# A two-layer graph network on 8192 nodes: who adds the sums of layer 0, and who prepares the first rows of the adjacency matrix

## The edit

It has two parts.

The sums of layer 0. The norm gives `h/2` instead of `h` (the factor is in `inverse_root`), so that masks of 2.0 times the parts need no further factor. TensorE opens every block's sum with one product of twice the identity and the parts of `h/2`, which adds `h` itself. VectorE then adds the three parts straight from PSUM with one reduction per block (`add_parts`), and adds `x` with one instruction per turn (`add_x`). ScalarE's copy and all of GpSimd's additions of layer 0 are gone. The load of the rows of `x` moves from step 6 of a turn to step 2 of the next, behind the store of the finished rows.

The first turn. For r = 1 to 5 of turn 0, ScalarE maps the loaded numbers with the sign of (a - 1) instead of VectorE's clamp (`compare`), and the constant at the evacuation becomes 0x5555 for these, which gives the same words. The first four halves are packed ahead of the turn instead of one. VectorE's clamps of these steps are gone, and `compare(1)` to `compare(5)` stand between ScalarE's steps of the first layer norm.

```diff
@@ -97,6 +97,7 @@
         bias_b = sb("bias_b", [P, D], F32)
         flag = sb("flag", [P, 1], I32)
+        minus_one = sb("minus_one", [P, 1], F32)
         d_abs = sb("d_abs", [P, 2], F32)
@@ -116,9 +117,10 @@
         mask0 = region(44 * KB, 8 * KB, U8).rearrange("p (s t i) -> p s t i", s=2, t=HALF)
         h_parts = region(52 * KB, 24 * KB, BF16).rearrange("p (t c d) -> p t c d", t=T, c=3)
-        TWOS = 0xAAAA
-        l0_sum = region(76 * KB, 6 * D * 4, F32).rearrange("p (s c d) -> p s c d", s=2, c=3)
+        TWOS, ONES = 0xAAAA, 0x5555
+        l0_sum = region(76 * KB, SUP * D * 4, F32).rearrange("p (b d) -> p b d", b=SUP)
         SD = SUP * D * 4
+        twice = region(77 * KB, P * 2, BF16)
@@ -197,20 +199,21 @@
                 self.wait(self.eng, self.sem, self.n)
-        def inverse_root(link, inv, var, t):
+        def inverse_root(link, inv, var, t, share=1.0):
             link(nc.vector.reciprocal(inv, inv))
             link(nc.vector.tensor_tensor(t, inv, inv, ALU.mult))
             link(nc.vector.tensor_tensor(t, t, var, ALU.mult))
-            link(nc.vector.tensor_scalar(t, t, -0.5, 1.5, ALU.mult, ALU.add))
+            link(nc.vector.tensor_scalar(t, t, -0.5 * share, 1.5 * share, ALU.mult, ALU.add))
             link(nc.vector.tensor_tensor(inv, inv, t, ALU.mult))
         x_in = [sem("x_in0"), sem("x_in1")]
         adj_landed = [sem(f"adj_landed{k}") for k in range(4)]
         clamped, packed, evacuated = sem("clamped"), sem("packed"), sem("evacuated")
+        first_clamped, compared = sem("first_clamped"), sem("compared")
         unpacked, multiplied, kept = sem("unpacked"), sem("multiplied"), sem("kept")
-        sum_copied, sum_added = sem("sum_copied"), sem("sum_added")
+        summed, x1_ready = sem("summed"), sem("x1_ready")
         consts_ready, v_chain, p_chain = sem("consts_ready"), sem("v_chain"), sem("p_chain")
@@ -256,6 +259,18 @@
         SIGN_AT, SPREAD_AT, SPLIT_AT = ((5, 6), (0, 1)), (0, 4), (1, 5)
         MULTIPLY_AT, COPY_AT = ((2, 3), (6, 7)), (3, 7)
+        COMPARED, PACKED = range(1, 6), 4
+        def in_early(turn, r):
+            return first(turn) and r <= COMPARED[-1]
+        def wait_early(eng, r, q):
+            if r == 0:
+                eng.wait_ge(first_clamped, q + 1)
+            else:
+                eng.wait_ge(compared, 2 * (r - 1) + q + 1)
@@ -373,7 +388,11 @@
                     for m in range(4 * NB):
-                        sp.wait_ge(clamped, done(turn * (4 * NB) + m + 1 - 4))
+                        if first(turn):
+                            if m >= 4:
+                                wait_early(sp, m // 2 - 2, m % 2)
+                        else:
+                            sp.wait_ge(clamped, done(turn * (4 * NB) + m + 1 - 4))
                         sp.dma_start(adj_in[:, m % 4, :],
@@ -388,7 +407,8 @@
             @block.vector
             def _(dve):
-                for s in (clamped, unpacked, kept, centred, wh_copied, low_ready, masks_ready):
+                dve.sem_inc(clamped, 2 * (COMPARED[-1] + 1))
+                for s in (clamped, unpacked, kept, summed, centred, wh_copied, low_ready, masks_ready):
                     dve.sem_inc(s, HEAD)
@@ -418,7 +438,7 @@
                     elif stage == 2:
                         dve.wait_ge(ln_a[k], 2)
-                        inverse_root(link, inv, var, t)
+                        inverse_root(link, inv, var, t, 0.5)
                         nc.vector.scalar_tensor_tensor(out=dst, in0=dst, scalar=0.0, in1=over_d(inv),
@@ -438,7 +458,8 @@
                             clamped_adj[:, r % 2, q * HALF // 2:(q + 1) * HALF // 2, :].rearrange("p t i -> p (t i)"),
                             adj_in[:, 2 * (r % 2) + q, :],
-                            0.0, 2.0, ALU.max, ALU.min, saturate=False).then_inc(clamped, 1)
+                            0.0, 2.0, ALU.max, ALU.min, saturate=False
+                            ).then_inc(first_clamped if in_early(turn, r) else clamped, 1)
@@ -462,6 +483,23 @@
                         op0=ALU.logical_shift_right, op1=ALU.bitwise_or).then_inc(kept, 1)
+                def add_parts(turn, b):
+                    dve.wait_ge(multiplied, done(turn * (2 * NB) + 2 * b + 2))
+                    if b == 0:
+                        dve.wait_ge(x1_ready, turn)
+                    nc.vector.tensor_reduce(
+                        out=l0_sum[:, b, :], in_=psum[:, 4 + b % 2, 0:3 * D].rearrange("p (c d) -> p d c", c=3),
+                        axis=AXX, op=ALU.add).then_inc(summed, 1)
+                def add_x(sup):
+                    dve.wait_ge(x_landed, sup * 16 + 16)
+                    dve.wait_ge(x1_stored, sup * 16)
+                    dve.wait_ge(centred, done(sup))
+                    dve.wait_ge(summed, done(sup * NB + NB))
+                    nc.vector.tensor_tensor(x1_sup, x_sup, l0_sum, ALU.add).then_inc(x1_ready, 1)
                 mean, inv, var, t4, d4 = (small[:, n, :] for n in range(5))
@@ -503,10 +541,8 @@
                     norm_early(stage, k)
                 clamp(0, 0)
-                for stage, k in ((2, 0), (1, 1)):
+                for stage, k in ((2, 0), (1, 1), (2, 1)):
                     norm_early(stage, k)
-                clamp(0, 1)
-                norm_early(2, 1)
                 LINKS = NB + 4 + 5
@@ -517,7 +553,7 @@
                     for r in range(2 * NB):
                         if r < 2 * NB - 1:
-                            if not (first(turn) and r == 0):
+                            if not in_early(turn, r + 1):
                                 clamp(turn, r + 1)
@@ -531,6 +567,13 @@
                             if r == 6:
                                 take_w_a()
+                        if r == 1 and not first(turn):
+                            add_parts(turn - 1, NB - 1)
+                            add_x(turn - 1)
+                        elif r in (3, 5, 7):
+                            add_parts(turn, r // 2 - 1)
+                        if first(turn):
+                            pass
                         elif r == 2:
@@ -571,6 +614,8 @@
                 turns(dve, body)
+                add_parts(TURNS - 1, NB - 1)
+                add_x(NS - 1)
                 edges_of(dve, 0, 0, 1, 1)
@@ -608,7 +653,10 @@
                 def pack(turn, r):
                     n = turn * (2 * NB) + r
-                    pe.wait_ge(clamped, done(n * 2 + 2))
+                    if in_early(turn, r):
+                        wait_early(pe, r, 1)
+                    else:
+                        pe.wait_ge(clamped, done(n * 2 + 2))
                     wait_apart(pe, evacuated, done(n + 1 - 2))
@@ -620,14 +668,17 @@
                     if r % 2 == 0:
-                        pe.wait_ge(sum_copied, done(turn * NB + r // 2 + 1 - 2))
+                        pe.wait_ge(summed, done(turn * NB + r // 2 + 1 - 2))
+                        nc.tensor.matmul(psum[:, bank, 0:3 * D], twice[:, :],
+                                         h_parts[:, bass.ds(turn * NB + r // 2, 1), :, :].rearrange(
+                                             "p t c d -> p (t c d)"), start=True, stop=False)
                     wait_apart(pe, unpacked, done(n + 1))
                     m8 = mask0[:, r % 2, :, :].bitcast(FP8)
                     for t in range(HALF):
                         tt = (r % 2) * HALF + t
                         last = nc.tensor.matmul(psum[:, bank, 0:3 * D], m8[:, t, :],
                                                 h_parts[:, tt, :, :].rearrange("p c d -> p (c d)"),
-                                                start=(tt == 0), stop=(tt == T - 1))
+                                                start=False, stop=(tt == T - 1))
                     last.then_inc(multiplied, 1)
@@ -685,11 +736,13 @@
                         pair_products(pairs, r)
                         if r < 2 * NB - 1:
-                            pack(turn, r + 1)
+                            if not (first(turn) and r + 1 < PACKED):
+                                pack(turn, r + 1)
                         elif not last_turn(turn):
                             pack(turn + 1, 0)
                         if first(turn) and r < 2:
                             pe.wait_ge(h_ready[r], 1)
+                            pe.wait_ge(consts_ready, 2)
                         multiply(turn, r)
@@ -709,7 +762,8 @@
                                 multiply_pair(sup, j, half)
-                pack(0, 0)
+                for r in range(PACKED):
+                    pack(0, r)
                 turns(pe, body)
@@ -767,20 +821,22 @@
                     act.wait_ge(kept, done(turn * NB + r // 2 + 1 - 2))
                     nc.scalar.activation(words4[:, r % 4, :, :].rearrange("p t w -> p (t w)"),
-                                         psum[:, r % 2, :], ACT.Copy, scale=-1.0, bias=float(TWOS)
+                                         psum[:, r % 2, :], ACT.Copy, scale=-1.0,
```

(87 more changed lines are left out.)

## The computation

```python
# layer 0
h = jnp.maximum(_layernorm(x, axis=-1), 0.0)
x = x + (jnp.matmul((adj == 1).astype(x.dtype), h) + h)
# layer 1
h = jnp.maximum(_layernorm(x, axis=-1), 0.0)
wh = h @ weight_w
e = leaky_relu((wh @ weight_a[:64, 0])[:, None] + (wh @ weight_a[64:, 0])[None, :], 0.01)
attention = softmax(jnp.where(adj > 0, e, -1e9), axis=1)
x = x + (attention @ wh + bias)
```

## The kernel as it stood

| | before |
|---|---|
| time, median of 3 runs | 1410.29 us (1408.53 to 1410.75) |
| the profiled execution: its time, its span | 1405.85 us, 1403.7 us |
| TensorE matmul busy | 1230.7 us (88%) |
| VectorE busy | 1164.1 us (83%) |
| ScalarE busy | 864.8 us (62%) |
| GpSimd busy | 382.8 us (27%) |
| mean granted TensorE clock | 0.964 |

### One profiled run, no edit

How to read it: one execution, slowest core, us unless ns; L and a number is a source line. 1 busy time by engine, 2 the same in 40 slices (tenths; PEclk the granted TensorE clock), 3 DMA queues, 4 the chain that set the end, 5 groups by cost and what they waited for, 6 DMA issues and landing times. The chain is left out here.

```text
span 1403.7 us, 43177 instructions
## 1 busy us (share of the span) xinstructions
PE 1230.7 (88%) x16597; PEld 1201.9 (86%) x16597; DVE 1164.1 (83%) x2291; ACT 864.8 (62%) x1572; POOL 382.8 (27%) x475
## 2 busy tenths in 40 slices
PE   0678787888889888888988898999999999999997
PEld 0667786888888788878888798999999999999997
DVE  7978888889988988999999756888887887777764
ACT  3222221654464455436445687899999999998891
POOL 3324434433542543354245222111111110000000
PEclk9989989999999999999999899999999999999999
DMA  7799999999999999999999202111111110000000
GB/s 248 292 410 404 389 396 396 366 408 360 380 385 373 364 360 401 359 376 380 384 366 377 73 5 68 63 47 38 38 38 38 38 39 17 16 17 16 10 1 9
DMA packets 78111, 306.87 MB, mean 219 GB/s; under 512 B 31376, under 2 KB 37584, under 8 KB 45264
## 3 DMA queue, kind: packets, MB, share of 16 engines
q1 hardware_dynamic: 53584, 287.73, 53.3%
q10 hardware_dynamic: 24448, 18.05, 4.1%
HBM read 290.64 MB, written 15.11 MB: 218 GB/s over the span
## 5 line engine op out<-in xcount | busy, mean ns | idle before, releaser
L359 PE MATMUL psum<-gparts,arena 128*128 128x195 bf16 x6784 | 585.8, 248 | 9.5 <-DVE arena L343 5.6
L359 PEld LDWEIGHTS psum<-gparts,arena 128*128 128x128 fp8e4 x6784 | 583.7, 98 | 11.3 <-issue 10.3
L308 ACT ACTIVATE arena<-arena,d_col 128x512 int8<-128x512 f32 x848 | 524.4, 709 | 42.4 <-DVE arena L340 39.9
L628 PE MATMUL psum<-arena 128*128 128x192 bf16 x4096 | 393.7, 259 | 34.3 <-DVE arena L450 28.1
L628 PEld LDWEIGHTS psum<-arena 128*128 128x128 fp8e4 x4096 | 363.0, 103 | 42.9 <-issue 36.8
L438 DVE TENSOR_SCALAR arena<-arena 128x2048 fp8e4<-128x2048 int32 x256 | 331.2, 1320 | 49.5 <-DMA arena<-adj 42.9
L614 PEld LDWEIGHTS psum<-pack,arena 128*128 128x128 fp8e4 x4096 | 116.9, 96 | 109.9 <-issue 109.1
L614 PE MATMUL psum<-pack,arena 128*128 128x16 bf16 x4096 | 121.6, 169 | 97.8 <-DVE arena L438 96.8
L769 ACT ACTIVATE arena<-psum 128x512 uint16<-128x512 f32 x128 | 76.1, 595 | 208.2 <-PE psum L614 207.8
L340 DVE TENSOR_TENSOR arena<-arena 128x2048 uint16<-128x2048 uint16 x106 | 129.9, 1226 | 46.9 <-ACT arena L308 42.1
L316 DVE TENSOR_SCALAR arena<-words 128x512 uint16<-128x512 uint16 (+1 forms) x424 | 105.4, 321 | 69.7 <-PE psum L359 65.4
(11 more groups left out here) (108 smaller groups left out, 808.7 us busy)
## 6 DMA issues: line engine op xcount, KB each, us to landing
arena<-adj SPq DMA_DIRECT2D x256, 1024.0 KB, 8.1
partial_sums<-gparts ACTq DMA_DIRECT2D x22, 390.0 KB, 8.1
arena<-partial_sums SPq DMA_DIRECT2D x11, 780.0 KB, 4.4
arena<-s_row SPq DMA_DIRECT2D x16, 256.0 KB, 3.4
pair_s<-s_row ACTq DMA_DIRECT2D x11, 256.0 KB, 3.5
arena<-x ACTq DMA_DIRECT2D x16, 128.0 KB, 14.5
x_rows<-arena ACTq DMA_DIRECT2D x16, 128.0 KB, 11.2
wh_rows<-arena ACTq DMA_DIRECT2D x16, 128.0 KB, 20.7
```

The costliest lines, as they stand in the source:

```text
L308: last = nc.scalar.activation(sign[:, h % 2, k, :], s_rows[:, par, :], ACT.Sign, bias=d_col[:, t:t + 1])
L359: last = nc.tensor.matmul(psum[:, 4 * par + b, g * 3 * DE:(g + 1) * 3 * DE], m[:, slot, (h % 2) * HC + k, b * P:(b + 1) * P].bitcast(FP8), ...
L628: last = nc.tensor.matmul(psum[:, bank, 0:3 * D], m8[:, t, :], h_parts[:, tt, :, :].rearrange("p c d -> p (c d)"), start=(tt == 0), stop=( ...
```

## Expected

The load of the adjacency matrix was taken to bound layer 0. Saving 8 us at the start and 1 us in steady turns, less 1 us lost at layer 0's end, gave 1402 us, range 1391 to 1410 us.

## Timing with the edit

Change in run time: -1.6%.

The kernel after the change takes 1386.45 us (median of 4 runs, 1383.43 to 1392.38) against 1409.41 us before, a ratio of 0.984 with a 95% interval of 0.981 to 0.987. A second series of the same kernel, beside the last experiment, gave 1389.77 us and 0.987 (0.983 to 0.990). So the change brings 18 to 23 us, where 8 were predicted.

A forecast was written before the change was run, and what follows sets the result against it.

The forecast's parts named there:

- Step 1: Start of layer 0: DMA share only 0.54; ScalarE takes over five halves, saving about 8 us, at most 11.
- Step 2: Steady turns of layer 0: the adjacency load bounds them at 381 GB/s, so changes to VectorE's work are mostly hidden.
- Step 3: Steady turns of layer 0: VectorE running beside a quieter GpSimd gains 1 us more.
- Step 4: Rival, most turns: VectorE sets the pace, 64 sums from PSUM add 21 us, giving 1423 us; slower had 0.07.
- Step 5: End of layer 0: VectorE waits for the last product before layer 1's masks, losing about 1 us.

The follow-up runs named there:

- the last experiment: The kernel after the change with 15 idle GpSimd operations a turn, each a memset that reads nothing: 1453.13 us, ratio 1.031 to the kernel before.

## Review

### Why the prediction was wrong

The prediction was that steady turns are bound by the transfers, so that a quieter GpSimd would bring 1 us there, and that the start would bring 8. The measured gain is 18 to 23 us. Of it 9.6 us came with the new first turn alone and 13.5 us with the new sums alone. **The main cause of the miss is that GpSimd's additions had been holding up VectorE's instructions, and that most of these holds reached the end.** With GpSimd's additions put back on numbers that nobody reads, the kernel took 1413.7 instead of 1386.5 to 1389.8 us, and the untouched clamp took 1339 instead of 1277 ns.

**Step 1, that the first turn has a hole and ScalarE fills it: right, and a little undersized.** The prediction had VectorE busy with the norm while the ring stood full. Between 20 and 46 us the DMA share went from 0.54 to 0.95. ScalarE's pass took 1.9 us as estimated, and its last half was done at 53.3 us, in the forecast range of 53 to 56. The last clamp of the first turn came 11 us earlier, and the new first turn alone made the kernel 9.6 us faster, where 8 were predicted with 11 as a bound.

**Step 2, that a DMA share of 0.98 from 200 to 500 us shows a limit of the transfers, which hides what is taken from VectorE: this step failed.** The share did not tell the two cases apart. In the turns without products of layer 1, one row of the busy times by stretch (90 to 240 us) ends with clock, DMA share and GB/s. The kernel before:

```profile
90.00:240.00 150.00, 118.06 (x1809) 110.82 (x1807) 130.34 (x258) 36.81 (x67) 64.25 (x87) 0.89 1.00 398
```

The kernel after:

```profile
90.00:240.00 150.00, 122.23 (x1913) 114.85 (x1910) 132.09 (x283) 33.86 (x56) 37.49 (x41) 0.92 1.02 415
```

The kernel after with VectorE's reductions done twice:

```profile
90.00:240.00 150.00, 122.68 (x1903) 115.38 (x1900) 135.21 (x297) 33.85 (x56) 36.95 (x41) 0.91 1.02 413
```

The kernel after with GpSimd's additions put back for nobody:

```profile
90.00:240.00 150.00, 119.00 (x1794) 111.73 (x1792) 131.15 (x267) 32.32 (x53) 67.64 (x87) 0.89 0.99 383
```

The same with memsets in place of these additions:

```profile
90.00:240.00 150.00, 114.10 (x1690) 106.01 (x1691) 136.94 (x255) 29.87 (x49) 77.98 (x84) 0.87 0.97 373
```

The share moves only from 0.97 to 1.02 in these five, while the rate goes from 373 to 415 GB/s. The rate goes with GpSimd's busy time (78, 68, 64 us against 37), and not with VectorE's: 135 us of VectorE with a quiet GpSimd still move 413 GB/s.

The transfers themselves were not what GpSimd slowed. In the turns 1 to 4 a transfer of 1 MiB took 7.97 us from issue to landing before the change, 8.07 and 7.96 us after it, 8.10 us with the additions put back and 7.53 us with the memsets. What changed is the time from the landing to the end of the VectorE instruction that frees the ring's slot: 2.64 us before, 2.14 and 2.16 us after, 2.74 us with the additions put back and 3.67 us with the memsets. The next transfer starts 0.17 us later in each of them, so the path goes through VectorE. The median packet of 8 KB took 309 ns before and after alike, while the mean fell from 324 to 315 ns between 90 and 240 us. In the kernel before, packets that started while a GpSimd operation ran took 330 ns, the others 334 (69 to 729 us).

In the turns with products of layer 1 (5 to 15) the relief came through only in part. From landing to the free slot it took 4.15 us before and 3.82 and 3.68 us after, but the transfers took 7.82 us before and 8.15 and 8.11 us after. Why they got longer is open. From the last clamp of turn 4 to that of turn 15 it took 533.7 us before and 534.2 and 526.0 us after.

**Step 3, that the relief of VectorE is worth 1 us: the term was mis-sized by more than ten times.** The additions put back cost 24 to 27 us. The size could be read in the trace of before. Of one line, these are the minimum, median and maximum in ns:

```profile
L438 DVE TENSOR_SCALAR arena<-arena x256: 1206/1227/1730, 20.4 to 778.5; 128x2048 fp8e4<-128x2048 int32 x128
L450 DVE TENSOR_SCALAR arena<-arena x449: 274/285/769, 79.7 to 737.3; 128x512 uint16<-128x512 uint16 x150
```

The means of the page are 1320 and 358 ns. Above the medians that is 256 x 93 + 512 x 73 ns = 61 us in which VectorE was held. It was held beside GpSimd: up to 729 us, 130 of 224 clamps had a GpSimd operation beside them and took 1399 ns, the others 1219. After the change it was 46 of 226. The GPSIMD Engine Reference of the Trainium skill says (section 8, Key points) that GpSimd shares its SBUF interfaces with VectorE, with contention for VectorE instructions in a two-port performance mode or with two SBUF inputs. The traces agree where they can be compared: the two-input AND of 2048 numbers takes 1.22 us alone and 1.70 us beside additions, and the reduction from PSUM takes 349 ns with GpSimd beside it and 350 without. The clamp and the spread have one input and are stretched too. That fits if they run in such a mode, but no trace names an instruction's mode.

**Step 4, the rival by which VectorE's added sums make the kernel slower by up to 21 us: half right as a mechanism.** The new work does cost something. Call excess what VectorE's instructions in layer 0 took above their undisturbed times: 78 us before and 43 us after the change. The kernel after with GpSimd's additions put back has the old holds (excess 74 us) and the new work. The kernel before with the new first turn alone has the old holds (78 us) and the old work. They took 1413.7 and 1398.2 us, so the new sums cost about 15.5 us by themselves, as far as the additions put back weigh like the old ones (GpSimd is busy for 406 us with them, and for 382 us with the old ones). The quiet GpSimd gives back 24 to 27, which leaves 8 to 12 us; the sums alone, against the kernel before, brought 13.5. Doubling 21 us of reductions cost only 4 to 7 us, so at that rate VectorE's 29 us explain an estimated 6 to 10 of the 15.5. The remainder stays open: TensorE's opening product, the lighter ScalarE and the moved load of x were not tried alone.

**Step 5, a loss of 1 us at the end of layer 0, where VectorE waits for the last product: not shown.** From the start of the last clamp to the end it took 625.2 us before and 626.1 and 627.6 us after. But it also took 626.1 us in the kernel with the new first turn alone, which ends layer 0 in the old way. So no run shows that this wait costs anything.

Two other paths can be set aside. The first is a result of GpSimd that comes late. In the kernel before, ScalarE's signs for layer 1 wait 18.9 us for GpSimd's sums; with the additions put back for nobody, no wait of another engine in layer 0 is put down to GpSimd, and yet the kernel is as slow as before the change. The second is TensorE, whose granted clock between 90 and 240 us was 0.92 after the change, 0.89 with the additions put back and 0.87 with the memsets. VectorE waited for TensorE only 0.7 and 8.0 us in these two kernels (69 to 750 us), which took 24 to 27 and 63 to 67 us more.

What is not settled is why a held instruction costs about 0.8 us per us and an added reduction a third or less. The traces show a part of it: with the reductions done twice the clamps waited 7 to 10 us less for transfers, and with the additions put back about as long as after the change (39.9 against 41.9 and 39.0 us). So the added reductions fell in part into VectorE's idle time and the holds did not. That the time follows the excess at two very different sizes (31 and 84 us more than after the change) speaks for the holds.

### What to carry to other kernels

Compare the mean of each VectorE instruction with its median or minimum of the same shape. A gap times the count is time in which something held it; look at what ran on the other engines just then. Work that leaves GpSimd may be worth more than the path it was on. A DMA share near 1 does not show that a load runs at its limit: look how long landed data waits until its slot is free, and whether other stretches of the same trace move more GB/s at the same share. Work that nobody waits for is not free, so a quiet engine beside the bounding loop has a price that only putting the work back shows.

### What the runs showed of the hardware

A GpSimd operation can hold a tiny VectorE instruction for its whole length. In the timeline of the kernel before, a scaling of 32 numbers per partition takes 3.88 us beside GpSimd's subtraction of 4.05 us. The same shape without a GpSimd operation beside it takes 0.18 us:

```profile
16.48 0.18 DVE L414 TENSOR_SCALAR gparts<-gparts 128x32 f32<-128x32 f32 x1
...
28.23 4.05 POOL L935 TENSOR_TENSOR gparts<-gparts,arena 128x2048 f32<-128x2048 f32 x1 [7.80 <-ACT arena L759]
28.44 3.88 DVE L418 TENSOR_SCALAR gparts<-gparts 128x32 f32<-128x32 f32 x1
```

A GpSimd memset, which reads nothing, holds VectorE as well. In the kernel with the memsets, the four spreads that start at 117.94 us take 916, 274, 911 and 274 ns, against 282 ns undisturbed. The first and the third each start while a memset runs, and end just after it:

```profile
116.89 1.83 POOL L1020 MEMSET gparts<- 128x780 f32 x1 [5.08 <-PE psum L682]
117.94 2.14 DVE L474 TENSOR_SCALAR arena<-arena 128x512 uint16<-128x512 uint16 x4
...
118.87 0.87 POOL L1021 MEMSET gparts<- 128x780 f32 x1 [0.15 <-POOL gparts L1020]
```

15 memsets a turn made the kernel 63 to 67 us slower. But not every instruction of VectorE is held by them: an operation on two inputs in SBUF (128x256) took 424 to 426 ns in all 8 cases with only memsets beside it, as undisturbed, and up to 790 ns beside additions of GpSimd. Reductions are not held by either: on average 347 to 351 ns from PSUM with and without GpSimd beside them, and 420 ns for one from SBUF (128x256) with a memset beside it, as with nothing beside it in the kernel after.
